# Smaller first and last pieces, score chunks at even distances and nine leading products in a TensorE-bound matmul kernel

**Profiler page.** One profiled execution on the slowest core, in us unless ns is written; L12 is line 12 of the kernel. 1 busy time (PEld: TensorE's weight loads), 2 busy tenths in 40 slices (PEclk: granted clock), 3 DMA queues, 4 the chain that ended last, 5 costly groups with the idle time before them and its releaser, 6 DMA issues.

```text
span 1419.7 us, 16743 instructions
## 1 busy us (share of the span) xinstructions
PE 1397.4 (98%) x6420; PEld 1159.6 (82%) x6420; DVE 1088.1 (77%) x1148; ACT 396.2 (28%) x500; POOL 87.5 (6%) x173
## 2 busy tenths in 40 slices
PE   7999999999999999999999999999999999999997
PEld 5887888888888788888888888888888888888886
DVE  6886668667766878988978987455678898897776
ACT  5444635455433112222112130111211222211110
POOL 0000000000000000000100001100000000000000
PEclk9999999999999999999999999999999999999999
DMA  8455743665537878987889998899977786777541
GB/s 300 171 197 201 267 165 145 243 235 176 205 139 253 297 280 318 350 315 286 314 290 344 362 329 298 292 339 384 357 288 273 278 309 225 271 268 268 198 145 75
DMA packets 112464, 370.92 MB, mean 261 GB/s; under 512 B 12528, under 2 KB 24960, under 8 KB 112384
## 3 DMA queue, kind: packets, MB, share of 16 engines
q1 hardware_dynamic: 89328, 285.95, 56.7%
q0 software_dynamic: 23056, 83.90, 15.5%
HBM read 281.70 MB, written 88.09 MB: 260 GB/s over the span
## 4 chain that ended last, share of the span: by engine, by line
PE 96%; DVE 2%; issue 1%; DMA 1%; SPq 0%; ACT 0%; POOL 0%; DVEq 0%; POOLq 0%; ACTq 0%
PE z_ps L1284 85%; PE e_ps L1249 6%; PE e_ps L1208 4%; DMA x_raw<-in_xT 1%; PE e_ps L1225 0%; DVE agg_w L1063 0%; DVE c_raw L1059 0%; PE e_ps L1234 0%; DVE c_buf L875 0%; PE e_ps L1236 0%; DVE dx_lo L1006 0%; SPq L546 0%; DVE temp L953 0%; SPq L568 0%; DVE temp L945 0%
## 5 line engine op out<-in xcount | busy, mean ns | idle before, releaser
L1284 PE MATMUL z_ps<-w_hi,x_hi 128*128 128x512 f32 x1792 | 559.3, 393 | 8.0 <-ACT w_hi L755 8.0
L1284 PE MATMUL z_ps<-w_lo,x_hi 128*128 128x512 f32 x1792 | 555.5, 390 | 1.8 <-DVE w_lo L905 1.8
L1284 PE MATMUL z_ps<-w_hi,x_lo 128*128 128x512 f32 x1792 | 554.3, 390 | 0.0
L1284 PEld LDWEIGHTS z_ps<-w_lo,x_hi 128*128 128x128 f32 x1792 | 336.7, 188 | 74.8 <-DVE w_lo L905 3.4
L1284 PEld LDWEIGHTS z_ps<-w_hi,x_lo 128*128 128x128 f32 x1792 | 336.9, 188 | 71.3
L1284 PEld LDWEIGHTS z_ps<-w_hi,x_hi 128*128 128x128 f32 x1792 | 330.3, 188 | 73.9 <-issue 10.1
L741 ACT CAST x_hi<-x_raw 128x1024 fp32r<-128x1024 f32 x80 | 84.2, 1052 | 618.2 <-PE z_ps L1284 592.4
L917 DVE TENSOR_TENSOR c_buf<-c_buf,z_ps 128x1024 f32<-128x1024 f32 x95 | 114.4, 1218 | 85.3 <-PE z_ps L1284 80.2
L945 DVE TENSOR_TENSOR temp<-temp,e_ps 128x1024 f32<-128x1024 f32 x63 | 76.8, 1218 | 77.2 <-PE e_ps L1249 76.9
L893 DVE TENSOR_TENSOR x_lo<-x_raw,x_hi 128x1024 fp32r<-128x1024 f32 x80 | 97.5, 1218 | 4.4 <-ACT x_hi L741 4.4
L1249 PE MATMUL e_ps<-z_hi,agg 128*128 128x512 f32 x256 | 91.4, 397 | 2.5 <-DVE z_lo L974 2.2
(11 more groups left out here) (114 smaller groups left out, 938.8 us busy)
## 6 DMA issues: line engine op xcount, KB each, us to landing
x_raw<-in_xT SPq DMA_DIRECT2D x190, 512.0 KB, 6.7
w_raw<-in_w SPq DMA_DIRECT2D x78, 512.0 KB, 6.1
c_buf<-partial_m SPq DMA_DIRECT2D x64, 512.0 KB, 5.3
fin<-in_x SPq DMA_DIRECT2D x64, 512.0 KB, 5.5
out<-fin POOLq DMA_DIRECT2D x63, 512.0 KB, 4.9
partial_m<-c_buf POOLq DMA_DIRECT2D x32, 512.0 KB, 3.0
w_raw<-in_w_rows SPq DMA_DIRECT2D x32, 512.0 KB, 4.5
partial_n<-c_buf POOLq DMA_DIRECT2D x32, 512.0 KB, 5.9
```

The lines of the kernel that those rows point to most:

```text
L1284: last = nc.tensor.matmul(z_of(n)[:, c, :], xt[:, s, kt * P:(kt + 1) * P], wt[:, j % W_RING, c * BANK:(c + 1) * BANK], start=(kt == 0 and ...
```

**Starting point.**

| what | before |
|---|---|
| time, median of 3 runs | 1424.84 us (1422.35 to 1425.18) |
| the profiled execution's own time | 1421.59 us |
| its span in the profile | 1419.7 us |
| TensorE (PE) busy | 1397.4 us, 98% of the span |
| VectorE (DVE) busy | 1088.1 us, 77% |
| ScalarE (ACT) busy | 396.2 us, 28% |
| GpSimd (POOL) busy | 87.5 us, 6% |
| DMA over the span | 261 GB/s |
| mean granted TensorE clock | 0.997 |

**Reference program.**

```python
# x [32, 128, 2048], float32; cond_128 [32, 128]; weight [2048, 2048]; centroids [64, 2048]
h = gelu(gelu(cond_128 @ W0 + b0) @ W1 + b1)
att = softmax(h @ W2 + b2)                       # [32, 8]
agg_w = einsum('bk,koi->boi', att, cond_weight)  # [32, 128, 128]
agg_b = att @ bias_k
mixed = einsum('boi,bih->boh', agg_w, x) + agg_b[:, :, None]
rows = mixed.reshape(-1, 2048)
hits = softmax(rows @ centroids.T / 0.1) > 0.01
query_sel, cluster_sel = any(hits, axis=1), any(hits, axis=0)
dense = rows @ weight.T + bias
out = x + where(query_sel[:, None] & cluster_sel[assignments][None, :], dense, 0)
```

**Modification.** The first tile of x arrives in pieces of 2, 2 and 4 blocks of kt (units 0 and 1 together: `FIRST_X`) and the first weight tile in two halves of columns; loads, splits and waits follow these pieces, and the small work at the start (h1, h2, logits, centroids) moves some steps later. The last unit is made in pieces of 512, 256 and 256 columns instead of two of 512. Its offset, mask and residual are partly applied ahead, so that one masked pass and one addition stand behind each mix; SyncE issues its stores instead of GpSimd. The score chunks stand at other steps. Nine products of a tile of ones run ahead of the first real product; nobody reads them.

```diff
+PIECES = [(0, 512), (512, 768), (768, 1024)]
...
-                stream += [(n, kt, (c,)) for c in range(2) for kt in range(KH)]
+                stream += [(n, kt, (c,)) for c in range(len(PIECES)) for kt in range(KH)]
...
-X_SUM_AT = {at: n + 4 for at, n in after(2, 5).items() if n >= 4}
-X_SUM_AT.update({9: 2, 12: 3, 25: 4, 26: 5, 33: 6, 35: 7})
+
+X_SUM_AT = {min(END[n] + 6, END[n + 1]): n + 4 for n in range(4, EARLY - 4)}
+X_SUM_AT.update({at: n + 4 for at, n in after(2, 5).items() if n >= EARLY - 4})
+X_SUM_AT.update({11: 2, 15: 3, 25: 4, 26: 5, 33: 6, 35: 7})
...
-DOTS = [12 + 38 * i // 16 if i < 16 else 4 * i - 14 for i in range(4 * UNITS)]
+DOTS = [12 + 3 * i if i < 16 else 60 + 178 * (i - 16) // 47 for i in range(4 * UNITS)]
...
+FIRST_X = [(0, 0, 2), (0, 2, 4), (1, 0, 4), (0, 4, 8), (1, 4, 8)]
+FIRST_X_SUM_AT = {1: 3, 5: 4}
+FIRST_X_SPLIT_AT = {3: 3, 7: 4}
+
+WARM = 9
...
+            load_first_w(0)
             load_first_x(0)
-            load_w(0, 0)
+            load_first_w(1)
             load_first_x(1)
             load_w(0, 1)
             load_w(0, 2)
-            load_x(1)
+            load_first_x(2)
+            load_w(0, 3)
+            load_first_x(3)
             sp.dma_start(packed[:, :], small_in).then_inc(small_in_done, 16)
-            load_w(0, 3)
             load_w(0, 4)
+            load_first_x(4)
+            load_w(0, 5)
             sp.dma_start(c_raw[:, :, :], cent).then_inc(cent_in, 16)
...
+            a, e = columns_of(FINAL)
+            slot = FINAL % FIN_RING
+            for c, (first, end) in enumerate(PIECES):
+                sp.wait_ge(fin_ready, FINAL + 1 + c)
+                sp.dma_start(out[batch_of(FINAL), :, a + first:a + end], fin[:, slot, piece(c)]).then_inc(pieces_out, 16)
...
+            def begin_final():
...
+                nc.vector.scalar_tensor_tensor(out=t, in0=t, scalar=query_sel[:, b:b + 1], in1=row_mask[:, a:e],
+                                               op0=ALU.mult, op1=ALU.mult).then_inc(begin_masked, 1)
...
+                nc.vector.tensor_tensor(fin[:, slot, :], fin[:, slot, :], t, ALU.add).then_inc(fin_begun, 1)
...
+            def mask_piece(c):
...
+                nc.vector.scalar_tensor_tensor(out=temp[:, FINAL % 2, piece(c)], in0=piece_e(c),
+                                               scalar=query_sel[:, b:b + 1], in1=row_mask[:, a + first:a + end],
+                                               op0=ALU.mult, op1=ALU.mult).then_inc(masked_ready, 1)
...
             add_first_x(0)
+            add_first_x(1)
             split_first_x(0)
-            split_w(0, 0)
-            add_first_x(1)
+            split_first_w(0)
+            split_first_w(1)
             split_first_x(1)
             split_w(0, 1)
-            add_x(1)
+            add_first_x(2)
+            split_first_x(2)
...
-            make_offset(FINAL)
-            combine_half(0)
             add_dense(FINAL - 1)
-            split_half(0)
+            combine_piece(0)
             mask_dense(FINAL - 1)
+            split_piece(0)
             add_residual(FINAL - 1)
-            add_half(0)
-            combine_half(1)
-            mask_half(0)
-            split_half(1)
-            residual_half(0)
-            add_half(1)
-            mask_half(1)
-            residual_half(1)
+            combine_piece(1)
+            mask_piece(0)
+            split_piece(1)
+            combine_piece(2)
+            finish_piece(0)
+            split_piece(2)
+            mask_piece(1)
+            finish_piece(1)
+            mask_piece(2)
+            finish_piece(2)
...
+            pe.wait_ge(ones_ready, 1)
+            for _ in range(WARM):
+                nc.tensor.matmul(z_of(2)[:, 0, 0:P], ones[:, :], ones[:, :], start=True, stop=True)
             for at in range(LENGTH):
```

More of the change, by code:

```diff
@@ L112 @@
 FIN_STORE_AT = after(10, 16)
+FIN_LOAD_AT[END[LAST - 3] + 8] = FIN_LOAD_AT.pop(END[LAST - 2] + 4)
+FIN_LOAD_AT[END[LAST - 2] + 8] = FIN_LOAD_AT.pop(END[LAST - 1] + 4)
 MIX_AT[END[LAST - 1] + 7] = MIX_AT.pop(END[LAST - 1] + 5)
@@ L175, in x_count, with w_count @@
 def x_count(n):
-    return n + 2
+    return n + 4
 def x_sums(n):
-    return n + 2 if n < EARLY else n + 2 - EARLY
+    return n + 4 if n < EARLY else n + 4 - EARLY
+def w_count(ph, kt):
+    return KH * ph + kt + 2
 def w_sums(ph, kt):
@@ L350, in adaln_ffn_kernel @@
         rowsum_dram = nc.dram_tensor("rowsum_all", [ROWS // 2, P], F32, kind="Internal").ap()
-        x_first_in = [sem(f"x_first_in{i}") for i in range(2)]
+        x_first_in = [[sem(f"x_first_in{i}_{which}") for which in range(2)] for i in range(3)]
+        w_first_in = sem("w_first_in")
         x_in = [sem(f"x_in{i}") for i in range(X_RING)]
@@ L390, in adaln_ffn_kernel @@
         fin_ready = sem("fin_ready")
-        half_made = sem("half_made")
+        piece_made = sem("piece_made")
+        begin_masked = sem("begin_masked")
+        fin_begun = sem("fin_begun")
+        pieces_out = sem("pieces_out")
         dx_hi_ready = sem("dx_hi_ready")
@@ L512, in columns_of, with piece, piece_z, piece_e @@
             return half * HALF, (half + 1) * HALF
+        def piece(c):
+            return slice(*PIECES[c])
+        def piece_z(c):
+            return z_of(LAST)[:, c, 0:PIECES[c][1] - PIECES[c][0]] if c < 2 else z_of(LAST - 2)[:, 0, 0:BANK // 2]
+        def piece_e(c):
+            return e_ps[:, c, 0:PIECES[c][1] - PIECES[c][0]] if c < 2 else z_of(LAST - 2)[:, 1, 0:BANK // 2]
         BANKS = [slice(c * BANK, (c + 1) * BANK) for c in range(2)]
@@ L539, in load_x, with load_first_x, load_first_w @@
                     sp.dma_start(x_raw[:, index % X_RING, :], xT[group, half, u, :, :]).then_inc(x_in[index % X_RING], 16)
-            def load_first_x(h):
+            def load_first_x(i):
+                n, first, end = FIRST_X[i]
                 for which, (group, half) in enumerate(X_BLOCKS[0]):
-                    slot = x_index(0, which)
-                    signal = x_in[slot] if h else x_first_in[which]
-                    sp.dma_start(x_raw[:, slot, BANKS[h]], xT[group, half, 0, :, BANKS[h]]).then_inc(signal, 16)
+                    slot = x_index(n, which)
+                    signal = x_in[slot] if end == KH else x_first_in[i][which]
+                    sp.dma_start(x_raw[:, slot, first * P:end * P], xT[group, half, n, :, first * P:end * P]).then_inc(signal, 16)
+            def load_first_w(h):
+                half, cols = W_BLOCKS[0][0]
+                signal = w_in[0] if h else w_first_in
+                sp.dma_start(w_raw[:, 0, BANKS[h]], w[half, cols, 0, :, BANKS[h]]).then_inc(signal, 16)
             def wait_raw_free(key):
@@ L561, in wait_raw_free @@
                 else:
-                    sp.wait_ge(w_lo_ready, KH * before[0] + before[1] + 1)
+                    sp.wait_ge(w_lo_ready, w_count(before[0], before[1]))
             def load_w(ph, kt):
@@ L625, in _ @@
             load_w(0, 2)
-            load_x(1)
+            load_first_x(2)
+            load_w(0, 3)
+            load_first_x(3)
             sp.dma_start(packed[:, :], small_in).then_inc(small_in_done, 16)
-            load_w(0, 3)
             load_w(0, 4)
+            load_first_x(4)
+            load_w(0, 5)
             sp.dma_start(c_raw[:, :, :], cent).then_inc(cent_in, 16)
-            for kt in range(5, KH):
-                load_w(0, kt)
+            load_w(0, 6)
+            load_w(0, 7)
             load_x(2)
-            sp.dma_start(wk[:, :, :], wk_T).then_inc(wk_in, 16)
             for g in range(2):
@@ L638, in _ @@
             load_x(3)
+            sp.dma_start(wk[:, :, :], wk_T).then_inc(wk_in, 16)
             load_x(4)
@@ L718, in _ @@
                     store_fin(place(FIN_STORE_AT[at]))
[L719 to L724, removed]
             for slot in range(FIN_RING):
-                stores = len(range(slot, FINAL + 1, FIN_RING)) + (slot == FINAL % FIN_RING)
+                stores = len(range(slot, FINAL, FIN_RING))
                 pool.wait_ge(fin_out[slot], 16 * stores)
@@ L741, in split_x, with split_first_x, split_first_w @@
                 nc.scalar.copy(x_hi[:, n % S_RING, :], x_of(n)).then_inc(x_hi_ready, 1)
-            def split_first_x(h):
-                act.wait_ge(x_summed, h + 1)
-                nc.scalar.copy(x_hi[:, 0, BANKS[h]], x_of(0)[:, BANKS[h]]).then_inc(x_hi_ready, 1)
+            def split_first_x(i):
+                n, first, end = FIRST_X[i]
+                act.wait_ge(x_summed, i + 1)
+                nc.scalar.copy(x_hi[:, n, first * P:end * P], x_of(n)[:, first * P:end * P]).then_inc(x_hi_ready, 1)
+            def split_first_w(h):
+                act.wait_ge(w_in[0] if h else w_first_in, 16)
+                nc.scalar.copy(w_hi[:, 0, BANKS[h]], w_raw[:, 0, BANKS[h]]).then_inc(w_hi_ready, 1)
             def split_w(ph, kt):
@@ L787, in split_dots_x @@
                 if pair == 0:
-                    act.wait_ge(x_summed, 1)
+                    act.wait_ge(x_summed, 3)
```

(134 more changed lines are left out.)

29 lines of the change are left out of this document (9 added, 20 removed).

**Outcome.** The edit saved 0.67% of the run time.

| what | before | after |
|---|---|---|
| time, median of 6 runs each | 1424.39 us (1422.35 to 1425.18) | 1414.26 us (1413.33 to 1416.77) |
| ratio of after to before | | 0.9933, 95% interval 0.992 to 0.9946 |
| the profiled execution's own time | 1421.59 us | 1416.17 us |
| its span | 1419.7 us | 1414.4 us |
| TensorE busy | 1397.4 us | 1402.8 us (99%), 4.2 us of it the products of ones |

The change is 10.1 us faster (0.7%). The two profiled executions lie only 5.3 us apart: before's was quicker than each of its six timed runs, after's near the slowest of its own. So the traces tell the places, and the medians the sizes.

What follows compares the result with a forecast made beforehand. TensorE, busy for 98% of the span, was taken as the bound, so only its idle time could be won: 3.3 us, about 3 and 2.8 sum to 9, from 1424.8 to about 1416 us, range 1411 to 1421.

Steps and rivals of the forecast that it cites:

- Start: At the kernel's start: first product near 5.6 us instead of 7.83, about 9 us lost instead of 12.3; 3.3 us gained.
- Products of ones: At the start: they fall into idle time; first real pairs, 1.19 us against 0.73 later, get quick, mostly hidden behind loads.
- Middle: TensorE waits 3.9 us in two places for scores; early chunks three steps apart instead of 2.4 gain about 3 us.
- End: After the last product of z: 6.4 us left instead of 9.2, by shorter passes and SyncE's store; 2.8 us gained.
- The strongest way to the other side: Later early chunks free x's slots late; VectorE stands at units 6 and 7's sums, holding TensorE: 1430 us; chance slower 0.05.

**Why the prediction was right in the sum, and wrong at the start.**

The prediction was 1416 us, 9 us faster, as the sum of three gains: 3.3 us at the start, 3 at the score chunks, 2.8 at the end. Measured were 1414.26 us against 1424.39. The main cause is the new, even spacing of the score chunks, with the sums of x for units 8 to 31 that moved with them: with these steps alone the old kernel took 1418.37 us against 1424.3, 5.9 us less. The new end alone gave 3.75 us, the new start alone 0.25 us, which is within its interval. Together 9.9 us, against 10.1 for the whole.

**Start: the step that failed.** It said that the first product would come near 5.6 us and that about 9 us would be lost instead of 12.3. The first product came at 6.13 us, but what counts is when the work stops breaking off. TensorE reached its 15th product at 15.91 us, where three executions of the old start reached it at 15.49, 16.00 and 16.48 us. The 14 products ahead are worth 3.2 us, so 12.7 us were lost, not 9. Two things ate the early first product, and neither was in the sum:

- *Order on engines that work in order.* On ScalarE and VectorE the splits of w for kt 2 stood behind the first half of unit 1's x, whose sum could start only at 12.31 us. With their order changed and nothing else, w for kt 2 was at hand by 10.5 us. TensorE then had no wait from 10 to 24 us, the same products started at 13.86 us, and the kernel took 1412.47 us (1411.67 to 1413.21; the fastest run of the changed kernel is 1413.33 us, but the intervals of the two ratios overlap). The old kernel had half of that order: its sum of unit 1's x stood ahead of w_lo for kt 2.
- *More, smaller loads.* Each costs SyncE 0.43 us plus 0.04, whether it carries 128 or 512 KB. In the first 8 us the changed kernel moved 1.4 MB (162 GB/s for 6 us, 192 for 2) and the old one 2.0 MB (208 for 6, 382 for 2). Three more traces with the same small loads moved 1.6 to 1.7 MB, and two more with the old ones 1.8 and 1.9 MB. With unit 0's first x loaded in two DMAs of 256 KB instead of four of 128 KB, the sum of unit 1's x started 1.6 us earlier and the 15th product came at 14.28 us; the time, 1414.75 us, did not follow, and why is open. The Trainium skill, DMA: Bandwidth & Descriptors, in the table of its section "Why a DMA increments its semaphore by 16 and not by 1", gives 512 sequencer cycles for a plain DMA and 2 KiB per partition as the least transfer that saturates the engines, for chips before the fast descriptor generation. The new pieces of x are 1 KiB per partition, and the traces agree with it in direction: 192 to 315 GB/s from 6 to 8 us in four with these pieces, 311 to 382 in three with the old loads.

**Products of ones.** It said that they fall into idle time, and that the first real pairs get quick, most of it hidden behind the loads. That they gain nothing held: without them 1414.21 us, with them 1414.26. That the first pairs get quick did not: in the changed kernel two products took 1.05 us and more until 12.9 us, with the ones and without. The traces show more. With the ones, products of the changed kernel were fast from 12.9 us, then fell back at 16.3 us (granted clock 0.57 from 16 to 20 us); without them they were slow until 18 us. The Trainium skill, TensorE: Matmul & The Clock Gate, "What's actually happening", says that "the default state is throttled, and activity releases the throttle." The slow first products agree; whether the ones' release is lost to the gaps behind them was not tried by itself. In the old kernel with the new start the first two products behind the ones took 0.50 us each and the granted clock was 0.50 from 8 to 14 us.

**Middle: right place, too small.** It said that the waits for scores, 3.9 us, would shrink to leave 3 us, as several steps would come between the scores and their need. They went, and one wait of 0.8 us (1.2 in the whole change) came for the split of a chunk's result. The long wait, 3.2 us, came from VectorE's fixed order: five passes of 1.22 us for other work stood between the products for the scores (104.13 us) and the pass that takes them up (110.86 us), and three steps of TensorE's stream were too few for that; now there are six. One of the five passes is a sum of x, and such sums moved in the same edit. What share of the gain is theirs was not tried by itself.

What was left out is what the longer wait did to the clock: after 3.2 us of standing still, TensorE worked from 113.7 to 117.1 us at a granted clock of 0.51, 13 products where the kernel with the chunks moved has 17 (the counts mix widths). At half speed 3.4 us of it lose about 1.7 us, an estimate. It is in all three traces with the old spacing (the old kernel, with the new end, with the new start; 0.51 to 0.56) and in none of the five with the new. 3.9 - 0.8 + 1.7 is 4.8 us. Two traces whose starts were equally slow (unit 0 copied at 32.97 and 32.92 us) show 5.2 us for it: unit 31 is copied at 443.47 us with the chunks moved, and at 448.68 us in the old spacing with the new end. The medians' 5.9 us is uncertain by about 2 us either way, so the two agree.

**End: right mechanism, 1 us too small.** It estimated 6.4 us instead of 9.2 from the last product of z to the end; it is 5.4 us, in the changed kernel and in the old one with this end alone. Passes over 256 columns take 0.42 us as estimated. The store was undervalued: from the last addition's end to the span's end are 2.3 us with SyncE and 3.8 with GpSimd. (The last store is also half as large, 128 KB against 256; which of the two counts was not tried by itself.) Against it, narrower products cost 0.3 us (15 take 1.80 us, 0.12 us each; 48 of them are 5.8 us, where 24 wide ones took 5.46), and three products of the last mix still wait 1.1 us for the split.

**The strongest way to the other side** was that VectorE would stand at late loads of x and hold TensorE, 1430 us. It did not come: between 20 and 400 us the changed kernel's TensorE has one wait, 1.2 us for the split of a chunk's result.

The pair of traces (5.3 us) and the medians (10.1) differ by chance of the two executions, as far as the traces tell. Before's was 2.8 us quicker than its median, and its start 1.5 us quicker than in the two other traces of that start (unit 0 copied at 31.45 us, against 32.92 and 32.97). The changed kernel's was 1.9 us slower than its median, and it has the stretch of lower clock at 16 us, about 1.7 us, and a wait of 0.8 us at 856 us for z_lo. How often its timed runs have these two is open.

**What to carry to other kernels.**

Judge a start by when unbroken work begins and how many products are done by then, not by the first product; look for the latest load that stands ahead of a needed split in the fixed order of ScalarE or VectorE. Where TensorE waits for a short pass of VectorE, count the long ones that stand ahead of it. Price a wait of TensorE with what its clock does behind it, as a wait of 3.2 us here cost about half as much again. Before making first loads small, check that the queues stay full: their share fell to 0.56 here. Compare starts over several executions: the old one differed by 1.5 us between three.

**What the runs showed of the hardware.**

- A store of 256 columns issued by SyncE ended the span 2.3 us after its data were ready; one of 512 columns by GpSimd took 3.8 us, with 0.54 us for the issue itself.
- Products of 256 columns go at 0.12 us each (15 in 1.80 us), near half of the 0.23 us of 512 columns, though each brings its own weight load.
- In the changed kernel the granted clock fell to its lower level at 16.3 us, though the two gaps of TensorE just before were only 1.2 and 0.5 us.
- One kernel's mean granted clock differs between executions: three of four timed runs with the wider loads had 0.997 and took 1414.08 to 1415.45 us, the fourth 1.0 and 1412.1 us. Only the fourth has a trace, so where the others' clock fell is not shown.
- Products at a granted clock shown as 1.00 in the window of 8 to 12 us took 1.05 us for two, as long as at 0.50: at the very start the recorded clock does not yet tell the speed, and the products' own durations do.
